# SP's answers to GpSimd's scatters: written out instead of looped, and one scatter more of slack

## The chip, the cores and the metric

The kernel runs on one NeuronCore of a Trainium2 chip. Its engines are TensorE (PE, with its weight loads PEld), VectorE (DVE), ScalarE (ACT), GpSimd (POOL) and SyncE (SP). The metric is the device time of one execution in microseconds. Before the change it is 8769.16 us, the median of three runs (8744.1 to 8783.47).

## The reference

Two layers of a graph transformer over 6250 nodes with 256 features and 200,000 edges, in float32. What is computed, cut to its structure:

```
xn = layernorm(x)
x  = x + graph_attention(xn, src, dst) + linear_attention_block(xn)
x  = x + top_k_ffn(layernorm(x))
xn = layernorm(x)
x  = x + segment_sum((xn @ W)[dst] * edge_weight, by=src) + b + linear_attention_block2(xn)
x  = x + mixture_of_2_of_8_experts(layernorm(x))
```

The first layer's edges come sorted by dst. The second layer sums over the edges by src, and for that the kernel sorts them by src itself.

## The kernel before

The 6250 nodes are 50 blocks of 125 rows; the dense work takes them two blocks at a time, in 25 chunks. The 200,000 edges, padded to 128 x 1564, are records of three floats. The sort by src has two parts. VectorE works out the place of each record (class Places), in batches of columns, between the chunks of dense work. GpSimd then writes each column of 128 records, 12 bytes each, to its places in DRAM with one indirect DMA (line 578). These are the 1564 scatters. They run in three goes, one for each object of the class Turns: "head" (1 turn), "a" beside the dense work of the first layer (18 turns) and "b" beside that of the second (27 turns). A turn is two halves of SLOT = 17 columns. Between "a" and "b" lies the edge attention, and after "b" the edge sums, which gather from the sorted records.

Three queues take part. SP loads the records and positions of a half into one half of a small buffer (lines 547 and 548), after a wait for the 17 scatters of the same half one turn earlier to have landed (semaphores sent). GpSimd waits for the load (filled), does a tiny addition (line 76), and issues 17 scatters.

The change touches the handshake between the two. Ahead of every scatter GpSimd waits for the count seen to reach the scatter's number and adds one to issued (lines 576 and 577). SP answers: it waits for issued to reach the number and adds one to seen (follow, lines 538 and 539). SP starts with AHEAD added to seen, so GpSimd can be AHEAD scatters ahead of SP's answers. In SP's program the answers 4 to 16 of a half come after the wait and the loads of the next half, and the answers 0 to 3 right after the loads of that half. So in every half GpSimd gets no further than scatter 5 until SP has seen the other half landed and has reloaded it.

The dense work of PE, ScalarE and VectorE beside it has no semaphore in common with the scatters within a pass; the stages end when all engines are done. Lines named later: 802, the first matmul group of a chunk in the first layer's second pass, whose end ScalarE's line 907 awaits; 1180 and 1323, the same in the second layer's first pass; 1372, ScalarE's start of a chunk in the second layer's third pass.

Of the kernel before, what the change touches and what calls it, by code (L numbers as in the profile page):

```python
# [35 lines left out]
LAG = 4  # L36
AHEAD = 6
RW = 3
# [6 lines left out]
SLOT = 17  # L45
# [56 lines left out]
def gps_kernel(nc, A, out):  # L102
# [13 lines left out]
    def end_phase():  # L116

        with nc.Block() as block:  # L118
            @block.sync
            def _(sp):  # L120
                for _, s in phase_sems:
                    sp.sem_clear(s)
        while phase_sems:
            phase_sems.pop()[0].__exit__(None, None, None)
# [21 lines left out]
    with ctx:  # L146
# [338 lines left out]
        class Mover:  # L485
# [11 lines left out]
            def sp(self, sp):  # L497
                m = SLOT
                if self.turns:
                    with loop(sp, self.turns) as k:  # L500
                        for h in range(2):
                            cols = bass.ds(k * (2 * m) + (self.at + h * m), m)
                            sp.wait_ge(self.sent[h], k * (16 * m) + self.before)
                            sp.dma_start(slot_rec[:, h, 0:m, :], spill_rec[self.which][:, cols, :]).then_inc(self.filled[h], 16)
                            sp.dma_start(slot_pos[:, h, 0:m], spill_pos[self.which][:, cols]).then_inc(self.filled[h], 16)
# [17 lines left out]

        class Turns:

            AHEAD = 2

            def __init__(self, name, turns):
                self.at, self.turns = moved[0], turns
# [3 lines left out]

            def sp(self, sp, first, n):

                def follow(i, h, a, b):
                    with loop(sp, b - a) as j:
                        sp.wait_ge(self.issued, i * (2 * SLOT) + (h * SLOT + a + 1) + j)
                        sp.sem_inc(self.seen, 1)  # L539

                def turn(i, k):
                    for h in range(2):
                        at = self.at + first * 2 * SLOT + h * SLOT
                        cols = bass.ds(i * (2 * SLOT) + at, SLOT)
                        if not (isinstance(i, int) and self.at + first == 0):
                            sp.wait_ge(sent[h], i * (16 * SLOT) + 8 * (self.at + first * 2 * SLOT))
                        sp.dma_start(slot_rec[:, h, :, :], spill_rec[1][:, cols, :]).then_inc(self.filled[h], 16)
                        sp.dma_start(slot_pos[:, h, :], spill_pos[1][:, cols]).then_inc(self.filled[h], 16)
                        if h:
                            follow(k, 0, 4, SLOT)  # L550
                        elif not (isinstance(k, int) and k == 0):
                            follow(k - 1, 1, 4, SLOT)
                        follow(k, h, 0, 4)

                if first == 0:
                    sp.sem_inc(self.seen, self.AHEAD)
                    turn(0, 0)
                    if n > 1:
                        first = 1
                        with loop(sp, n - 1) as i:  # L560
                            turn(i, i + 1)
                        first = 0
                elif n:
                    with loop(sp, n) as i:
                        turn(i, i + first)
                if first + n == self.turns:
                    follow(self.turns - 1, 1, 4, SLOT)

            def pool(self, pool):

# [1275 lines left out]
        def step(t, s):  # L1846
            return t * RING + s

        def near(t, s, n):

            if isinstance(t, int) and not 0 <= t * RING + s + n < NS:
                return None
            return t + (s + n) // RING, (s + n) % RING
# [5 lines left out]
        def edge_softmax(edge):  # L1859
# [4 lines left out]
            with ExitStack() as c:  # L1864
# [31 lines left out]
                with nc.Block() as block:  # L1896
# [72 lines left out]
                    def _(act):  # L1969
# [19 lines left out]
                        def body(t, s):  # L1989
                            d, x = s % 2, step(t, s)  # L1990
                            if near(t, s, AHEAD):
                                step_records(act, *near(t, s, AHEAD))
                            if near(t, s, 3):
# [8 lines left out]

                        for i in range(AHEAD):
                            step_records(act, 0, i)
# [398 lines left out]
```

## Time and profile before

| | us |
|---|---|
| median of 3 runs | 8769.16 |
| the profiled execution: time, span | 8769.16, 8767.5 |
| PE busy | 5038.2 |
| GpSimd busy | 4719.7 |
| VectorE busy | 3691.2 |
| ScalarE busy | 1848.4 |
| scatters of line 578: busy, GpSimd's idle time ahead of them | 1553.6, 980.3 |

Busy is the time in which an engine executes; idle ahead of a group is how long the engine stood before its instructions, with what ended that wait. "SPq L539" is SP's answer; "issue" means that nothing the profile shows was waited for; "remote" that a semaphore came from something that the profile does not tell. Ends of matmuls are modelled.

### The profile page before, as it was taken

To read this page: it belongs to the slowest core of one execution; us is meant where nothing else is said; L and a number is where in the kernel's file an instruction comes from. 1 tells how busy PE (TensorE), PEld (TensorE's weight loads), DVE (VectorE), ACT (ScalarE), POOL (GpSimd) and SP (SyncE) were. 2 spreads that over 40 slices of the span, in tenths; PEclk is the share of its full clock that TensorE was granted. 3 is DMA by queue.
4 is the path that set the end of the run, shared out by engine and by line. 5 is a ranking of instruction groups with operands and counts; after the bars stand their busy time and mean duration, and the time that the engine had idled before them with its cause. 6 is when DMAs were issued, how large, how long until landed. Compare 5 with 4: busy or idle time off the path is not lost. (4 is left out here: it accounts for less than half of the span.)

```text
span 8767.5 us, 128943 instructions
## 1 busy us (share of the span) xinstructions
PE 5038.2 (57%) x23474; PEld 3903.6 (45%) x23475; DVE 3691.2 (42%) x14369; ACT 1848.4 (21%) x4706; POOL 4719.7 (54%) x5589
## 2 busy tenths in 40 slices
PE   0454465666666666666266565685544444444589
PEld 0343344544444455555145454474333333333367
DVE  7453344444454455555434321353333333333355
ACT  6112232333333333333112121120000000000044
POOL 2576615555555555554655546614666666666600
PEclk9876767787888888888578787797777777777799
DMA  3100003333333233332100010002333333333300
GB/s 83 32 4 6 3 10 87 86 85 84 79 83 83 75 81 81 79 77 65 32 2 3 2 26 9 3 1 57 91 91 91 90 91 91 91 91 90 86 24 18
DMA packets 505323, 495.44 MB, mean 57 GB/s; under 512 B 374863, under 2 KB 402136, under 8 KB 504408
## 3 DMA queue, kind: packets, MB, share of 16 engines
q0 software_dynamic: 200192, 432.72, 18.0%
q1 hardware_dynamic: 154712, 33.52, 2.1%
q10 hardware_dynamic: 150271, 27.46, 1.8%
q8 instruction: 66, 1.08, 0.1%
q14 instruction: 82, 0.66, 0.0%
HBM read 463.03 MB, written 30.23 MB: 56 GB/s over the span
## 5 line engine op out<-in xcount | busy, mean ns | idle before, releaser
L1816 POOL DMA_INDIRECT XN<-table,XN x3128 | 2988.2, 955 | 997.7 <-issue 941.7
L578 POOL DMA_INDIRECT records<-slot_rec,slot_pos x1564 | 1553.6, 993 | 980.3 <-SPq L539 554.6
L2126 PE MATMUL gcn_psE<-XN,gcn_pE 128*125 x3520 | 1114.9, 481 | 1224.9 <-DVE gcn_pE L2142 997.1
L2126 PEld LDWEIGHTS gcn_psE<-XN,gcn_pE 128*125 128x125 f32 x3520 | 823.0, 243 | 1516.8 <-issue 1356.3
L1947 PE MATMUL gat_psE<-XN,gat_pE 128*125 x3520 | 1122.6, 474 | 550.5 <-issue 390.1
L1947 PEld LDWEIGHTS gat_psE<-XN,gat_pE 128*125 128x125 f32 x3520 | 772.3, 231 | 745.0 <-issue 614.0
L76 POOL TENSOR_TENSOR cell<-cell 1x1 int32<-1x1 int32 x874 | 163.7, 187 | 1610.9 <-remote 506.1
L2154 DVE TENSOR_TENSOR X<-X,gcn_psE 125x256 f32 x440 | 184.6, 420 | 1539.9 <-remote 1073.0
L2142 DVE TENSOR_SCALAR gcn_pE<-iota_n,gcn_lk,gcn_rec 128x125 f32<-128x125 f32 x1760 | 501.4, 362 | 16.0
L2208 ACT ACT_TABLE_LOAD x1 | 1.3, 1283 | 2346.4 <-PEq L118 2346.4
L1930 PE MATMUL gat_psS<-XN,gat_kTs 32*125 32x128 f32 x3520 | 257.9, 368 | 295.5 <-DVE gat_df L2045 211.7
L2039 DVE COPY gat_mo<-edge_m 125x1 f32 x440 | 67.8, 154 | 846.3 <-remote 624.7
L2001 ACT ACTIVATE gat_pE<-gat_psP 128x500 f32<-128x500 f32 x440 | 258.2, 587 | 783.1 <-PE gat_psP L1938 476.7
L1180 PE MATMUL b_bank<-room,b_wf 128*128 128x250 f32 x800 | 243.8, 463 | 271.0 <-ACT room L1323 145.3
L1938 PE MATMUL gat_psP<-ident,XN 125*128 125x125 f32 x1760 | 310.9, 306 | 118.2 <-ACT gat_sc L1997 93.6
L2028 DVE TENSOR_SCALAR gat_pen<-gat_psB,iota_p 125x512 f32<-125x512 bf16 x440 | 328.7, 747 | 54.2 <-remote 43.6
L1938 PEld LDWEIGHTS gat_psP<-ident,XN 125*128 125x128 f32 x1760 | 256.7, 165 | 210.9 <-ACT gat_sc L1997 113.1
L1930 PEld LDWEIGHTS gat_psS<-XN,gat_kTs 32*125 32x125 f32 x3520 | 163.2, 216 | 384.9 <-issue 221.2
L1180 PEld LDWEIGHTS b_bank<-room,b_wf 128*128 128x128 f32 x800 | 180.0, 237 | 332.9 <-ACT room L1323 160.2
L2054 DVE SCALAR_TENSOR_TENSOR edge_l<-edge_l,gat_scl,gat_rsl 125x1 f32 x440 | 98.5, 224 | 523.3 <-remote 273.1
L1996 ACT ACTIVATE XN<-XN,gat_nm 125x512 f32<-125x512 f32 x440 | 311.9, 709 | 14.1 <-issue 14.1
L2040 DVE CUSTOM_DVE_ANT_0 XN<-gat_psS,gat_pen 125x512 f32<-125x512 f32 x440 | 304.4, 692 | 0.0
(454 smaller groups left out, 8221.9 us busy)
## 6 DMA issues: line engine op xcount, KB each, us to landing
XN<-table,XN POOLq DMA_INDIRECT x3128
records<-slot_rec,slot_pos POOLq DMA_INDIRECT x1564
XN<-records SPq DMA_DIRECT2D x782, 6.0 KB
gat_rec<-records ACTq DMA_DIRECT2D x440, 6.0 KB
gcn_rec<-records ACTq DMA_DIRECT2D x440, 6.0 KB
table<-XN ACTq DMA_DIRECT2D x5, 1250.0 KB
table<-room ACTq DMA_DIRECT2D x25, 250.0 KB
out_x<-X SPq DMA_DIRECT2D x25, 250.0 KB
```

What stands on the lines that cost most here:

```text
L578: pool.indirect_dma_start(out=rec_d[1], out_offset=bass.IndirectOffsetOnAxis(ap=slot_pos[:, h, j:j + 1], axis=0), in_=slot_rec[:, h, j, :] ...
L1180: last = pe.matmul(psH[i % 2][:, 0:TOK], wf1[:, j, i * P:(i + 1) * P], xT[:, j, :], start=(j == 0), stop=(j == KF - 1))
L1816: pool.indirect_dma_start(out=rows_t[:, s, j, :], out_offset=None, in_=table, in_offset=bass.IndirectOffsetOnAxis(ap=rec_g[:, s, j, 1:2].b ...
L1930: last = pe.matmul(psS[0:B, j, :], kTs[r, d, :], qT[r, d, :], start=True, stop=True)
L1938: last = pe.transpose(psP[:, j * B:(j + 1) * B], pT[:, d, j * P:(j + 1) * P], ident[0:B, 0:B])
L1947: last = pe.matmul(psE[0:B, 0:D], pE[:, d, j * B:(j + 1) * B], rows_t[:, slot_of(g), j, 0:D].rearrange("p a w -> p (a w)"), start=(j == 0) ...
L1996: act.activation(pT[:, d, :], S[:, d, :], ACT.Exp, bias=nm[:, d:d + 1], scale=SC, accum_out=rs[:, d:d + 1])
L2001: act.activation(pE[:, d, :], psP[:, 0:SUB * B], ACT.Copy).then_inc(p_done, 1)
L2028: dve.tensor_scalar(pen[:, d, :], psB[0:B, :], iota_p[0:B, 0:1], -BIG, ALU.not_equal, ALU.mult).then_inc(pen_done, 1)
L2040: st(dve.tensor_tensor_reduce(out=S[:, d, :].rearrange("p (j n) -> p j n", j=SUB), in0=psS[0:B, :, :], in1=pen[:, d, :].rearrange("p (j n) ...
L2126: last = pe.matmul(psE[d][0:B, 0:D], pE[:, d, j, :], rows_t[:, slot_of(g), j, :].rearrange("p a w -> p (a w)"), start=(j == 0), stop=(j == ...
L2142: last = dve.tensor_scalar(pE[:, d, j, :], iota_n[:, :], lk[:, d, j:j + 1], rec_t[:, s, j, 2:3], ALU.is_equal, ALU.mult)
```

## The change

SP's answers are no longer hardware loops but instructions in a row, with the count that each waits for formed from the turn's number and a constant; and AHEAD is 3 instead of 2.

```diff
--- before.py
+++ after.py
@@ -523,7 +523,7 @@
 
         class Turns:
 
-            AHEAD = 2
+            AHEAD = 3
 
             def __init__(self, name, turns):
                 self.at, self.turns = moved[0], turns
@@ -533,9 +533,9 @@
 
             def sp(self, sp, first, n):
 
-                def follow(i, h, a, b):
-                    with loop(sp, b - a) as j:
-                        sp.wait_ge(self.issued, i * (2 * SLOT) + (h * SLOT + a + 1) + j)
+                def follow(i, h, some):
+                    for j in some:
+                        sp.wait_ge(self.issued, i * (2 * SLOT) + h * SLOT + j + 1)
                         sp.sem_inc(self.seen, 1)
 
                 def turn(i, k):
@@ -547,10 +547,10 @@
                         sp.dma_start(slot_rec[:, h, :, :], spill_rec[1][:, cols, :]).then_inc(self.filled[h], 16)
                         sp.dma_start(slot_pos[:, h, :], spill_pos[1][:, cols]).then_inc(self.filled[h], 16)
                         if h:
-                            follow(k, 0, 4, SLOT)
+                            follow(k, 0, range(4, SLOT))
                         elif not (isinstance(k, int) and k == 0):
-                            follow(k - 1, 1, 4, SLOT)
-                        follow(k, h, 0, 4)
+                            follow(k - 1, 1, range(4, SLOT))
+                        follow(k, h, range(4))
 
                 if first == 0:
                     sp.sem_inc(self.seen, self.AHEAD)
@@ -564,7 +564,7 @@
                     with loop(sp, n) as i:
                         turn(i, i + first)
                 if first + n == self.turns:
-                    follow(self.turns - 1, 1, 4, SLOT)
+                    follow(self.turns - 1, 1, range(4, SLOT))
 
             def pool(self, pool):
```

GpSimd's program keeps its order. SP's is shorter in kinds of instructions and has more of them written out. One turn of "a" in SP's queue, from the loads of half 0 to the end of the turn's first answers, before the change; L87 and L99 are the loop, sent the wait for landed scatters, and the wait for a_issued the answer:

```order
L547 ISA [waits sent0]
L547 DMA slot_rec<-spill_rec 128x51
L548 REGISTER_ALU
L548 DMA slot_pos<-spill_pos 128x17
L87 UNCONDITIONAL_BRANCH
L87 ISA
L99 REGISTER_ALU [waits a_issued]
L99 COMPARE_AND_BRANCH
L547 ISA [waits sent1]
L547 DMA slot_rec<-spill_rec 128x51
```

And after it, the same turn from the same load on; x12 and x3 count rows that read alike:

```order
L547 ISA [waits sent0]
L547 DMA slot_rec<-spill_rec 128x51
L548 REGISTER_ALU
L548 DMA slot_pos<-spill_pos 128x17
L538 ISA
L538 REGISTER_ALU [waits a_issued] x12
L538 ISA [waits a_issued]
L538 REGISTER_ALU [waits a_issued] x3
L547 ISA [waits a_issued,sent1]
L547 DMA slot_rec<-spill_rec 128x51
```

The loads and the waits for sent stay where they were. Each answer has now one register instruction and its wait, without the loop's step and branch.

## Rows read from the trace of the kernel before

**Rows 1.** The page's costliest groups: busy us, mean ns, idle us before, releasers.

```profile
L578 POOL DMA_INDIRECT records<-slot_rec,slot_pos x1564 | 1553.6, 993 | 980.3 <-SPq L539 554.6
```

**Rows 2.** Lines: count, ns min/median/max, first and last start; one row of timeline.

```profile
L578 POOL DMA_INDIRECT records<-slot_rec,slot_pos x1564: 955/961/2528, 142.5 to 5741.5; - x196
...
1134.90 0.96 POOL L578 DMA_INDIRECT records<-slot_rec,slot_pos  x1 [0.30 <-issue]
...
L907 ACT ACTIVATE room<-a_bank x25: 590/590/591, 696.3 to 1255.8; 128x500 f32<-128x500 f32 x25
...
L1372 ACT ACTIVATE room<-b_bank x25: 584/588/589, 5347.8 to 5942.0; 128x500 f32<-128x500 f32 x25
```

**Rows 3.** Windows with and without scatters: busy us (x instructions), PE's clock, DMA.

```profile
860.00:1060.00 200.00, 93.16 (x363) 70.39 (x361) 64.80 (x232) 49.45 (x74) 133.99 (x145) 0.71 0.03 3
1150.00:1250.00 100.00, 78.54 (x289) 58.77 (x288) 51.85 (x191) 39.10 (x58) 0.00 (x0) 0.73 0.00 0
4560.00:4630.00 70.00, 70.00 (x334) 59.82 (x334) 56.52 (x217) 25.58 (x54) 0.00 (x0) 0.98 0.00 1
4700.00:4900.00 200.00, 101.18 (x400) 81.49 (x398) 46.48 (x155) 30.03 (x63) 134.96 (x143) 0.74 0.03 3
5060.00:5110.00 50.00, 50.00 (x273) 44.29 (x273) 32.92 (x83) 21.53 (x39) 0.00 (x0) 1.00 0.13 39
5150.00:5300.00 150.00, 77.18 (x325) 62.70 (x325) 6.22 (x9) 25.23 (x45) 96.20 (x106) 0.74 0.09 18
5400.00:5700.00 300.00, 182.43 (x738) 148.42 (x739) 100.61 (x405) 48.77 (x97) 198.03 (x214) 0.77 0.03 3
5760.00:5930.00 170.00, 155.31 (x815) 137.44 (x813) 106.79 (x444) 53.83 (x106) 0.00 (x0) 1.00 0.00 1
```

**Rows 4.** Timeline at 1110 us: start, us, instruction, [idle before <-releaser].

```profile
1103.98 2.15 PE L802 MATMUL a_bank<-room,a_wq 128*128 128x250 f32 x8
...
1109.83 0.96 POOL L578 DMA_INDIRECT records<-slot_rec,slot_pos  x1 [1.19 <-SPq L539]
...
1114.05 0.59 ACT L907 ACTIVATE room<-a_bank 128x500 f32<-128x500 f32 x1 [15.68 <-remote]
```

**Rows 5.** Timeline at 1200 us, without scatters.

```profile
1202.66 1.86 PE L802 MATMUL a_bank<-room,a_wq 128*128 128x250 f32 x8
...
1204.55 0.59 ACT L907 ACTIVATE room<-a_bank 128x500 f32<-128x500 f32 x1 [4.71 <-PE a_bank L802]
```

**Rows 6.** Timeline at 4750 us, PE, GpSimd and ScalarE.

```profile
4745.85 0.58 PE L1180 MATMUL b_bank<-room,b_wf 128*128 128x250 f32 x2 [0.92 <-issue]
...
4766.21 1.41 POOL L578 DMA_INDIRECT records<-slot_rec,slot_pos  x1 [0.30 <-issue]
...
4767.26 0.47 ACT L1323 ACTIVATE room<-b_bank,b_bf 128x250 f32<-128x250 f32 x1 [25.50 <-remote]
```

**Rows 7.** SP's compare-and-branch of its loops, ns min/median/max.

```profile
L99 SPq COMPARE_BRANCH  x1726: 1/43/1388, 141.8 to 8762.2; - x192
```

**Rows 8.** Timeline at 866 us.

```profile
866.66 0.96 POOL L578 DMA_INDIRECT records<-slot_rec,slot_pos  x1 [2.12 <-SPq L539]
...
868.84 0.59 ACT L907 ACTIVATE room<-a_bank 128x500 f32<-128x500 f32 x1 [14.29 <-remote]
```

**Rows 9.** Timeline of GpSimd, its three long holds.

```profile
415.82 0.97 POOL L578 DMA_INDIRECT records<-slot_rec,slot_pos  x1 [32.50 <-SPq L539]
...
4645.75 0.96 POOL L578 DMA_INDIRECT records<-slot_rec,slot_pos  x1 [91.05 <-SPq L539]
...
5120.53 0.96 POOL L578 DMA_INDIRECT records<-slot_rec,slot_pos  x1 [125.56 <-SPq L539]
```

**Rows 10.** GpSimd's waits (us in total, times, longest); SP's loads (KB, us to landing).

```profile
POOL cell L76 <- DMA slot_pos<-spill_pos: 51.5, 2, 39.5
...
slot_pos<-spill_pos SPq DMA_DIRECT2D x92, 8.5 KB, 1.8
```

**Rows 11.** Timeline of ScalarE, two more starts of line 907.

```profile
1083.02 0.59 ACT L907 ACTIVATE room<-a_bank 128x500 f32<-128x500 f32 x1 [15.31 <-remote]
...
1140.12 0.59 ACT L907 ACTIVATE room<-a_bank 128x500 f32<-128x500 f32 x1 [8.68 <-PE a_bank L802]
```

## The prediction

> **What bounds the kernel now.** I began with the page: its 40 slices and its costliest groups. The span is 8767.5 us; this execution's time is 8769.2 us, which is also the median of the three runs shown, so 1.7 us lie around the span and sum and median need no conversion. The chain of waits on the page covers only the last stage, so it says nothing of the stretches that the change touches. The changed code paces one thing: the 1564 scatters of records that GpSimd issues (line 578), up to 1135 us into the span and again from 4171 to 5742 us. They are busy 1553.6 us, and GpSimd stands idle 980.3 us ahead of them, 554.6 us of it put down to SP's answers of line 539 [rows 1].
>
> Next I asked whether GpSimd's end sets a stage's end. It does not. In the first layer the last scatter starts at 1134.9 us and the activations of line 907, one for each iteration, go on to 1255.8 us; in the second layer the last scatter starts at 5741.5 us and line 1372 goes on to 5942.0 us [rows 2]. So GpSimd is off the chain that ends either stage. What ends them is PE, ScalarE and VectorE handing 25 chunks round.
>
> Then I compared this chain with and without scatters beside it, in windows chosen inside one pass each [rows 3]. Matmuls per microsecond, with scatters against without: first layer, second pass 363/200 = 1.82 against 289/100 = 2.89, a ratio r of 0.63; second layer, first pass 400/200 = 2.00 against 334/70 = 4.77, r 0.42; its second pass 325/150 = 2.17 against 273/50 = 5.46, r 0.40; its third 738/300 = 2.46 against 815/170 = 4.79, r 0.51. The granted clock (a share of 2.4 GHz) differs too, 0.71 to 0.77 against 0.98 to 1.00 in the second layer; but in the first it is 0.71 against 0.73 and the ratio is still 0.63, so the clock is not the main cause. The cause shows in the timeline: PE's matmuls of line 802 end at 1106.1 us, and ScalarE, which waits only for them, starts line 907 at 1114.05 us, "remote" [rows 4]; without scatters the same step takes 1202.66 + 1.86 = 1204.52 to 1204.55 us [rows 5]. In the second layer the gap is 21 us (PE done at 4746.43 us, ScalarE at 4767.26 us) [rows 6]. What PE posts is late while GpSimd scatters. SP suffers as well: a compare-and-branch of its loops takes 43 ns at the median and up to 1388 [rows 7].
>
> What the scatters cost now: they run for T = 1553.6 + 980.3 - 249 (three long holds, below) = 2285 us, 1.46 us each. With r about 0.49, the mean of the four ratios, they take (1 - 0.49) x 1.46 = 0.75 us apiece from the others, 1564 x 0.75 = 1170 us in all. That is an upper reading, since the head's 34 scatters have little beside them. A change of a tenth in this price outweighs anything else here.
>
> **The change, part by part.** (1) The hardware loops on SP go: one answer was a wait with its increment, an add, a compare-and-branch and the loop's register step, four instructions; it becomes the wait and at most one register step. (2) AHEAD goes from 2 to 3: GpSimd may be one scatter further ahead of SP. The DMAs of SP (92 + 92 loads) and their place in the sequence stay, and so do GpSimd's instructions. Nothing is removed from PE, ScalarE or VectorE.
>
> What this takes from GpSimd's idle time: of 980.3 us, 1564 x 0.30 = 469 us is the least gap, seen ahead of most scatters [rows 2, 6]. Three long holds come from VectorE's positions, for which SP waits, and not from the handshake: 125.6, 91.1 and 32.5 us, 249 us [rows 9]. 980 - 469 - 249 = 262 us are short holds, such as the 1.19 and 2.12 us ones [rows 4, 8]. SP, when it is stalled, takes up to about 0.7 us or more for each of its instructions [rows 7]; with half of them and one scatter more of slack I let 200 of the 262 us go. The bounds are 100 (the hold after SP's wait for the other half remains) and 262. SP's queue behind the waits holds only the two loads of the next half; they may come a little earlier, and the 17 scatters of the other half, 22 us and more, hide their landing. So the loads are worth nothing either way; with this cover gone they would cost 92 x 1.8 us, the landing time, at most [rows 10].
>
> In the second layer 91 and 126 us of GpSimd's time are waits for VectorE's positions. A GpSimd that is faster by some 60 us before each reaches these waits earlier and stands longer. This costs nothing and hands the others some time alone.
>
> So GpSimd's own time shrinks by about 200 us, hidden. What reaches the end is how fast the other engines progress meanwhile. With W the others' work alone, the stages last T + (W - rT). Shortening T by 200 us gives 200 us back and loses what the others had done in them. The trace has no long stretch of scatters without holds, so this is bounded from both sides: at best r stays 0.49 and 200 x (1 - 0.49) = 102 us are gained. At worst progress is made only in the holes between scatters. Over the passes of [rows 3] holes are about 0.34 of the time (GpSimd is busy 134 of 200 us, 135 of 200, 96 of 150 and 198 of 300), and progress 0.49, which is 0.49/0.34 = 1.44 us of the others' work for each microsecond of hole. 200 us of holes less lose 288 and gain 200: 88 us slower.
>
> I take the second. The holds are not random: they come when SP itself is stalled, that is, when what PE posts is late too; the handshake is a valve that throttles GpSimd exactly then. In [rows 4] ScalarE is released at 1114.05 us, after a hole of 1.19 us, in [rows 8] at 868.84 us after one of 2.12 us. Against it: in [rows 6] the release at 4767.26 us came beside a scatter that had only the least gap, 0.30 us, ahead of it. I put the price at 80 us: 8769 + 80 = 8849, say 8850 us, 0.9% slower.
>
> SP's branches show the spread of [rows 7], and the instructions that replace them are fewer. The Trainium skill ("Runtime: NRT & Kernel Launch", section on instruction fetch mechanics) says that runtime control flow is expensive and that kernels prefer to be unrolled. By that rule the written-out answers are a plain gain and the time is that of the third case below; the trace agrees that SP's branches can be slow. But a quicker SP is here also a looser hold on GpSimd.
>
> **The rivals.** *Every scatter has a fixed price (no change).* If a scatter takes 0.75 us from the others however densely it comes, 1564 scatters take the same 1170 us and the time stays at 8769. For it: in the four windows with scatters GpSimd is busy 64 to 67% of the time, and the matmul rate is 1.8 to 2.5 in four different passes, though alone it is 2.9 to 5.5 [rows 3]; that looks like a fixed allotment beside each scatter. Against: it leaves unexplained why releases follow holes. It also covers that the edits do nothing: GpSimd's last scatter would then start near 1135 and 5742 us again. Range 8730 to 8810.
>
> *The pace of the others does not depend on the density (faster).* Three cases are told apart by what denser scatters do, and this is the third. Then 200 us less of scattering are worth 102 us: 8667, and 8718 for 100 us, 8635 for 262. For it: line 907 starts at 1083.02, 1114.05 and 1140.12 us, iterations of 31 and 26 us [rows 4, 11], and the longer one had the hole of 1.19 us in it, which gave no help that shows. Against: PE's posts are late only while scatters run, so more of them should hurt more.
>
> *The valve is what holds the stages together (much slower).* The forecast's mechanism in full strength: if the pace falls from 0.49 to 0.36, 2285 us of scattering become 2085 and do 751 instead of 1120 us of the others' work, 369 - 200 = 169 us slower: 8938. The sign turns at r = (1120 - 200)/2085 = 0.44: below it the change is a loss, above it a gain. I count it with the forecast, as its upper end.
>
> **How the numbers follow.** What can be told from no change here is about 0.5%, 44 us. Slower, by hole-fed progress: 0.43. Fixed price: 0.30. Pace independent of density: 0.27. The likeliest gives 8850; its own range is 8800 to 8950. So faster 0.27, same 0.30, slower 0.43; what the fixed price case spills over the 0.5% on either side the others spill into it. The range that leaves 2 in 10 out is 8680 to 8950: half of the third case, whose bounds are 8635 and 8718, lies in it.
>
> **What would show it.** GpSimd's idle time ahead of line 578 falls from 980 to about 780 us, or stays near 980 if VectorE's holds take it up; the share put down to SP shrinks but for two holds of over 91 and 126 us. The last scatter of the first layer starts some 60 to 90 us before 1135. Line 907's last start is later than 1255.8 us if I am right, and matmuls for each microsecond beside scatters drop below 1.8 to 2.5; they stay if the pace is independent. If the end of either layer moves earlier, the forecast is wrong in its sign; if GpSimd's idle time does not fall, step one is wrong.

## The result, and the profile after

The changed kernel takes 9115.27 us (median of 4 runs, 9109.55 to 9116.47) against 8773.19 us of the kernel before beside it (8744.1 to 8783.47): a ratio of 1.0383, 95% interval 1.0357 to 1.0409. It is slower, as forecast, but by four times as much, and outside the range given.

| | before | after |
|---|---|---|
| span of the profiled execution, us | 8767.5 | 9118.2 |
| mean granted clock of TensorE | 0.788 | 0.770 |
| busy us of PE / DVE / ACT / POOL | 5038 / 3691 / 1848 / 4720 | 5043 / 3692 / 1841 / 4694 |
| last start of line 907 / of line 1372, us | 1255.8 / 5942.0 | 1392.9 / 6296.2 |

No engine has more work. The span is 350.7 us longer, and line 1372's last start is 354.2 us later [rows 2]: all of it has been lost by then, 137.1 us of it by line 907's last start in the first layer. What comes after line 1372's last start takes the same time (2825.5 us before, 2822.0 now).

The page of after, its row of the scatters (busy us, mean ns, idle us before and what ended it):

```profile
L578 POOL DMA_INDIRECT records<-slot_rec,slot_pos x1564 | 1540.0, 985 | 1071.3 <-SPq L539 626.5
```

The lines of after (count, ns min/median/max, first and last start):

```profile
L578 POOL DMA_INDIRECT records<-slot_rec,slot_pos x1564: 952/958/2531, 142.6 to 5968.8; - x196
...
L907 ACT ACTIVATE room<-a_bank x25: 588/588/589, 794.3 to 1392.9; 128x500 f32<-128x500 f32 x25
...
L1372 ACT ACTIVATE room<-b_bank x25: 582/587/588, 5715.3 to 6296.2; 128x500 f32<-128x500 f32 x25
```

GpSimd's idle time rose, from 980.3 us [rows 1] to 1071.3. The timeline of after shows where: the three long holds (in brackets, the idle us before a scatter) are longer.

```profile
431.98 0.96 POOL L578 DMA_INDIRECT records<-slot_rec,slot_pos  x1 [52.27 <-SPq L539]
...
4839.32 0.96 POOL L578 DMA_INDIRECT records<-slot_rec,slot_pos  x1 [134.24 <-SPq L539]
...
5366.36 0.95 POOL L578 DMA_INDIRECT records<-slot_rec,slot_pos  x1 [181.87 <-SPq L539]
```

They were 32.50, 91.05 and 125.56 us [rows 9]. Without them the scatters took 1553.6 + 980.3 - 249 = 2285 us before and take 1540.0 + 1071.3 - 368 = 2243 us now. GpSimd gained 42 us, not 200.

The windows of after, one in each pass and beside scatters (length, then busy us and instructions of PE, PEld, DVE, ACT, POOL, then PE's clock and the DMA):

```profile
860.00:1060.00 200.00, 65.83 (x227) 48.81 (x226) 43.00 (x159) 31.05 (x47) 131.59 (x144) 0.60 0.03 3
4900.00:5100.00 200.00, 73.50 (x280) 58.72 (x279) 37.82 (x124) 20.78 (x44) 136.19 (x146) 0.66 0.03 3
5400.00:5600.00 200.00, 78.05 (x282) 62.12 (x282) 4.84 (x7) 20.79 (x37) 132.80 (x145) 0.64 0.07 13
5720.00:5920.00 200.00, 75.51 (x294) 60.59 (x292) 29.94 (x121) 19.35 (x38) 133.75 (x146) 0.65 0.03 3
```

Here is the loss. TensorE starts 1.14, 1.40, 1.41 and 1.47 matmuls per microsecond; before it was 1.82, 2.00, 2.17 and 2.46, and 2.89, 4.77, 5.46 and 4.79 without scatters [rows 3]. The ratio r of with to without fell from 0.63, 0.42, 0.40, 0.51 (mean 0.49) to 0.39, 0.29, 0.26, 0.31 (mean 0.31). GpSimd's scatters are hardly denser: 144 to 146 in 200 us, where it was 141 to 145. The sum closes to a tenth: the scatters took 2285 x (1 - 0.49) = 1165 us from the others before, and take 2243 x (1 - 0.31) = 1548 us now, 383 us more, against 351 measured.

One piece of the second layer's first pass in the timeline of after (start, us, instruction, idle before it and what ended it):

```profile
5099.61 1.85 PE L1180 MATMUL b_bank<-room,b_wf 128*128 128x250 f32 x8
...
5117.65 0.95 POOL L578 DMA_INDIRECT records<-slot_rec,slot_pos  x1 [0.30 <-issue]
5120.36 0.96 POOL L578 DMA_INDIRECT records<-slot_rec,slot_pos  x1 [1.76 <-remote]
5123.15 0.96 POOL L578 DMA_INDIRECT records<-slot_rec,slot_pos  x1 [1.83 <-SPq L539]
...
5136.57 0.83 ACT L1323 ACTIVATE room<-b_bank,b_bf 128x250 f32<-128x250 f32 x2 [42.10 <-remote]
...
5137.09 2.45 PE L1180 MATMUL b_bank<-room,b_wf 128*128 128x250 f32 x5 [35.63 <-ACT room L1323]
```

TensorE is done with this chunk at 5099.61 + 1.85 = 5101.46 us. ScalarE waits for nothing else and starts at 5136.57 us, 35.1 us later; TensorE then waits for ScalarE. Between them GpSimd scattered, with two stops of 1.8 us. Before, the delay of this step in [rows 6] was 21 us, and the longest of line 1323 in that trace 23.9 us (TensorE done at 4819.24 us, ScalarE at 4843.13 us). The waits of ScalarE (line, waited for, us in total, times, longest) say the same: the longest is 47.2 us now, 27.6 before.

```profile
ACT room L1323 <- remote: 371.3, 24, 47.2
```

What TensorE's neighbours post to each other is hardly late in these passes. Behind the same kind of wait in the first layer, line 907 (ScalarE) starts at 1028.61 us, and then all goes hand in hand:

```profile
1030.51 0.62 ACT L909 ACTIVATE room<-room 128x500 f32<-128x500 f32 x1
...
1031.16 0.68 DVE L1003 SCALAR_TENSOR_TENSOR room<-a_bank,room 128x500 f32<-128x500 f32 x1 [34.09 <-issue]
...
1031.90 2.12 PE L812 MATMUL a_bank<-a_kvd,room 128*125 128x132 f32 x8 [30.43 <-issue]
```

ScalarE ends at 1031.13, VectorE starts 0.03 us later, ends at 1031.84, and TensorE starts 0.06 us later. The semaphore events in the trace of after say the same of the window 860 to 1060 us, as far as they are recorded: 18 of TensorE's 21 come over 0.5 us after the instruction that posts them, 12 of VectorE's 62 (by 1.2 us at most) and none of ScalarE's 16. SP is slow too: each of its waits and register instructions takes up to 1.4 us.

### The profile page after: what moved, and what is told of

It reads as the page before. It is cut to its first block and busy times, and to the rows that moved or that the text cites. A ratio compares the mean times of both kernels' runs of the same rounds, so it can differ in the third digit from the quotient of the medians.

```text
span 9118.2 us, 125529 instructions
## 1 busy us (share of the span) xinstructions
PE 5042.9 (55%) x23474; PEld 3911.4 (43%) x23475; DVE 3691.8 (40%) x14369; ACT 1841.3 (20%) x4706; POOL 4694.4 (51%) x5589
## 5 line engine op out<-in xcount | busy, mean ns | idle before, releaser
L578 POOL DMA_INDIRECT records<-slot_rec,slot_pos x1564 | 1540.0, 985 | 1071.3 <-SPq L539 626.5
L1947 PE MATMUL gat_psE<-XN,gat_pE 128*125 x3520 | 1142.1, 480 | 541.0 <-issue 361.6
L1180 PE MATMUL b_bank<-room,b_wf 128*128 128x250 f32 x800 | 224.1, 440 | 320.8 <-ACT room L1323 176.4
```

Of the source, the lines that this page charges most:

```text
L578: pool.indirect_dma_start(out=rec_d[1], out_offset=bass.IndirectOffsetOnAxis(ap=slot_pos[:, h, j:j + 1], axis=0), in_=slot_rec[:, h, j, :] ...
L1180: last = pe.matmul(psH[i % 2][:, 0:TOK], wf1[:, j, i * P:(i + 1) * P], xT[:, j, :], start=(j == 0), stop=(j == KF - 1))
L1947: last = pe.matmul(psE[0:B, 0:D], pE[:, d, j * B:(j + 1) * B], rows_t[:, slot_of(g), j, 0:D].rearrange("p a w -> p (a w)"), start=(j == 0) ...
```

## The experiments

A "stop" below is idle time of GpSimd between two scatters beyond the usual 0.30 us. Ratios are to the kernel before, run beside each kernel on the same chip, with 95% intervals; that kernel's own median was 8780 to 8860 us there, so times of different groups compare by their ratios.

### Which part of the change costs the time

The two parts apart. AHEAD = 3 alone, in the kernel before:

```diff
-            AHEAD = 2
+            AHEAD = 3
```

> The kernel before with AHEAD = 3 alone; SP's answers stay hardware loops. If the slack does it (GpSimd gets one scatter further before SP's stall holds it, so fewer holes among the scatters), most of the 342 us come back here: 8950 to 9120 us. If the written-out answers do it (a quicker SP holds GpSimd less often), it stays within 50 us of 8773. If the two only work together, 8800 to 8900.

Measured: 8847.78 us, ratio 0.9986 [0.9961, 1.001]; the kernel before took 8859.97 us beside it. The written-out answers alone (the diff of the change, with AHEAD left at 2):

> The changed kernel with AHEAD = 2: written-out answers alone. If the slack does it, 8720 to 8820 us. If the quicker SP does it, 8950 to 9120 us, with fewer than the 219 holes of 0.6 us and more that the kernel before has among its scatters. A fixed price for each scatter would give 8773 in both.

Measured: 9189.85 us, ratio 1.0364 [1.0312, 1.0415]. The whole loss is in the written-out answers, which leave 146 stops of 0.6 to 8 us among the scatters in place of 219. AHEAD = 3 does nothing.

AHEAD was then moved further, the loops kept: to 1, and to 17, with which GpSimd needs no answer within a half.

> The kernel before with AHEAD = 1: GpSimd may not issue a scatter before SP has answered the last one. By the theory of holes the scatters take longer, but the others progress more beside them: 8550 to 8750 us. If what counts is how long the scatters last in all, or their count, it is 8773 or slower.

> The kernel before with AHEAD = 17: GpSimd is held only by loads and landings, hardly ever by SP's answers. By the theory of holes this is the worst of the four, 9200 to 9500 us, with PE's posts late by up to a whole half (22 us) and more. If the pace of the others did not depend on holes it would be the fastest, near 8650.

Measured: AHEAD 1 gives 0.9972 [0.995, 0.9994]; AHEAD 17 gives 1.0228 [1.0174, 1.0283]. Both missed what I expected: AHEAD 1 brought next to nothing (its scatters have 215 stops of 0.6 to 8 us, no more than before), and AHEAD 17 cost less than forecast. Without its holds within a half GpSimd makes things worse, but a stop is left at the end of most halves. The timeline of the kernel with AHEAD 17:

```profile
5028.72 0.96 POOL L578 DMA_INDIRECT records<-slot_rec,slot_pos  x1 [0.30 <-issue]
5031.92 0.69 SPq L547 DMA_DIRECT2D slot_rec<-spill_rec  x1
5032.65 0.33 SPq L548 DMA_DIRECT2D slot_pos<-spill_pos  x1
5034.55 0.18 POOL L76 TENSOR_TENSOR cell<-cell 1x1 int32<-1x1 int32 x1 [4.87 <-DMA slot_pos<-spill_pos]
```

SP, slow with its loops, issues the next half's loads only at 5031.92 us, so GpSimd stops for 4.87 us. Is it SP's slowness, then, or the form of its stream? Three kernels: the changed one with its waits doubled, the changed one with AHEAD 17, and one with no reports and answers at all.

```diff
                         sp.wait_ge(self.issued, i * (2 * SLOT) + h * SLOT + j + 1)
+                        sp.wait_ge(self.issued, i * (2 * SLOT) + h * SLOT + j + 1)
+                        sp.wait_ge(self.issued, i * (2 * SLOT) + h * SLOT + j + 1)
                         sp.sem_inc(self.seen, 1)
```

> The changed kernel (answers written out, AHEAD 3), but with the wait for each scatter's report written three times before each answer, so that SP again spends several instructions on an answer, as the loop did. Theory 1 (SP's slowness was what made GpSimd stop often, and each stop lets late reports of TensorE through): the ratio to the kernel before goes back towards 1.00, at most 1.015, GpSimd's idle time before the scatters falls below 1050 us and the number of stops of 0.6 to 8 us rises from about 140 towards 220. Theory 2 (the written-out stream itself, its length or how it is fetched, delays the others): the ratio stays at 1.036 or rises, since the stream is longer still.

Measured: 9087.82 us, ratio 1.0294 [1.0251, 1.0336]. Only one of the two added waits shows in the trace as an instruction of its own (1564 of them), so SP executes about three instructions for an answer, between the changed kernel's two and the loop's four. None of theory 1's three marks came: the ratio is above 1.015, GpSimd's idle time before the scatters is 1090 us, and the stops of 0.6 to 8 us are 145, hardly more than the change's 139. So the edit did not bring the stops back, and it decides nothing between the two theories. That the ratio moved by 0.009 towards the kernel before, with a longer stream, speaks a little against theory 2.

```diff
-            AHEAD = 3
+            AHEAD = 17
```

> The changed kernel with AHEAD 17, so that GpSimd never waits for an answer within a half of 16 scatters, while SP's written-out answers stay. Theory 1 (SP's form acts only through holding GpSimd): the time of the looped kernel with AHEAD 17, ratio 1.023, within 0.005. Theory 2 (the written-out stream acts by itself): clearly above it, 1.035 or more.

Measured: 9278.06 us, ratio 1.0523 [1.049, 1.0557]. By what I had written this was for theory 2. It need not be: the looped kernel with AHEAD 17 has the stop of about 5 us in most of its 92 halves (67 of 3 to 8 us), and here, with the quicker SP, 14 such stops are left. I had taken the two for alike in GpSimd's stops, and they are not. Stops put in on purpose, below, decide between the theories.

```diff
-                            pool.wait_ge(self.seen, i * (2 * SLOT) + h * SLOT + j + 1)
-                            pool.sem_inc(self.issued, 1)
```

(and on SP the answers with them)

> The kernel before without any reports and answers between GpSimd and SP within the halves: GpSimd never waits for SP there, and SP executes none of the 16 waits and increments of a half. Theory 1 (only GpSimd's stops matter): ratio 1.02, as AHEAD 17 with the loop (1.023). Theory 3 (the traffic of reports and answers itself costs the others something, whoever waits): clearly below 1.02, 1.00 or less.

Measured: 9534.06 us, ratio 1.0809 [1.0776, 1.0841]. I had expected 1.02 or less. Without SP's stream, written out or looped, the time is the longest of all, and the stops of 0.6 to 8 us add up to the least (112 of them, 134 us). The answers' worth is that they stop GpSimd. Two windows, the first in a search by VectorE and TensorE just before the second layer's first pass, the second in that pass:

```profile
4600.00:4800.00 200.00, 3.49 (x12) 2.97 (x12) 22.71 (x141) 0.00 (x0) 145.30 (x159) 0.50 0.04 3
5130.00:5330.00 200.00, 37.19 (x99) 24.50 (x99) 9.61 (x31) 5.73 (x12) 147.95 (x161) 0.53 0.04 3
```

and some of its timeline in the first of them:

```profile
4751.87 0.58 PE L1151 MATMUL b_bank<-b_cnt,ones 125*125 125x3 f32 x2 [15.52 <-remote]
...
4760.82 0.08 DVE L1441 DVE_READ_ACCUMULATOR b_tot<-b_v,b_cand 125x1 f32 x1
...
4768.67 0.58 PE L1151 MATMUL b_bank<-b_cnt,ones 125*125 125x3 f32 x2 [16.22 <-remote]
...
4769.29 0.22 DVE L1449 TENSOR_SCALAR_CACHE_REDUCE b_ge<-b_bank,b_kk 125x3 f32<-125x3 f32 x1 [8.38 <-issue]
...
4786.17 0.58 PE L1151 MATMUL b_bank<-b_cnt,ones 125*125 125x3 f32 x2 [16.92 <-remote]
```

In 200 us TensorE runs 12 matmuls, two every 17 us or so, and its clock is 0.50, the lower of its two levels (1.2 of 2.4 GHz), while GpSimd scatters 159 times. The kernel before takes the same step (line 1155 there) in 2.7 us, also beside scatters:

```profile
4301.80 0.58 PE L1155 MATMUL b_bank<-b_cnt,ones 125*125 125x3 f32 x2 [2.12 <-DVE b_tot L1445]
...
4304.54 0.58 PE L1155 MATMUL b_bank<-b_cnt,ones 125*125 125x3 f32 x2 [2.16 <-DVE b_tot L1445]
```

The engines have next to nothing to compute here; they wait for reports, and these are not TensorE's. TensorE waits only for VectorE's line 1441, which is done at 4760.90 us, and starts at 4768.67, 7.8 us later; TensorE is done at 4769.25, and VectorE starts line 1449 at 4769.29. So VectorE's reports can be late too. In the pass itself (the second window) TensorE runs 0.50 matmuls per microsecond.

### Stops of GpSimd, put in on purpose

The kernel before, with GpSimd waiting for all its scatters to land after every fourth one:

```diff
                                 in_=slot_rec[:, h, j, :], in_offset=None).then_inc(sent[h], 16)
+                            if j % 4 == 3:
+                                pool.wait_ge(sent[h], i * (16 * SLOT) + (8 * self.at + 16 * (j + 1)))
```

> The kernel before, with GpSimd also waiting after every fourth scatter until all scatters of the half so far have landed, some 4 deliberate stops per half of 16. Theory 1 in the form that the number of stops counts (each lets the late reports of TensorE through): TensorE's work beside the scatters goes faster than in the kernel before, its rate beside them above 0.63, 0.42, 0.40 and 0.51 of that without; the scatters' own time grows by about 2 us per stop, 4 x 61 x 2 = 490 us of page time, and the ratio is 0.98 to 1.00. Rival (the stops only cost GpSimd time, the others gain nothing): ratio above 1.02.

Measured: 8633.98 us, ratio 0.9789 [0.976, 0.9818]. A window of the second layer's first pass:

```profile
4350.00:4550.00 200.00, 196.11 (x933) 166.34 (x932) 148.96 (x553) 70.07 (x148) 116.53 (x118) 0.99 0.03 3
```

and two scatters in the timeline of the first layer's second pass:

```profile
905.03 0.95 POOL L578 DMA_INDIRECT records<-slot_rec,slot_pos  x1 [2.02 <-SPq L539]
906.29 0.95 POOL L578 DMA_INDIRECT records<-slot_rec,slot_pos  x1 [0.30 <-issue]
```

4.67 matmuls per microsecond, against 4.77 with no scatter at all [rows 3]: with a stop of about 2.0 us after every four scatters the others run at full pace beside them. The stop is longer than the landing. By the trace's semaphore events the scatter ahead of it, from 902.06 to 903.01 us, has landed at 904.15, 1.1 us after its end; the rest of the stop is GpSimd's way to its next scatter. (The Trainium skill, "DMA: Bandwidth & Descriptors", in the section on the anatomy of a DMA on GpSimd's path, gives some 2.0 us of fixed time for one such transfer; the 2.1 us from this scatter's start to its landing agree.) Now the scatters set the end: they last until 1299.3 and 5819.3 us, while the activations that the kernel before has in lines 907 and 1372 start for the last time at 942 and 5530 us. The same stops in the changed kernel:

> The changed kernel (written-out answers, AHEAD 3) with GpSimd also waiting after every fourth scatter until all of the half's so far have landed. Theory 1 (the written-out answers cost time only because GpSimd stops less often): with stops of its own the ratio to the kernel before is that of the looped kernel with the same stops, 0.979, within 0.005. Theory 2 (the written-out stream costs time of its own): 1.00 or more.

Measured: 8584.01 us, ratio 0.9772 [0.9749, 0.9795], equal to the looped kernel's 0.9789. With these stops the written-out stream costs nothing of its own that shows. Whether such stops do as well without any reports and answers was not measured. Fewer stops, after every fifth and every eighth scatter of a half:

> The kernel before with a stop after every fifth scatter of a half (3 stops in 17 scatters instead of 4). With 4 stops TensorE's passes were done at 942 and 5530 us, long before the scatters (1299 and 5819), so that the scatters set the end of each stage. Theory 1 (each stop lets the late reports through, and costs GpSimd about 1.75 us): the scatters take some 160 us less, the passes some more, ratio to before 0.965 to 0.978. Rival (the gain hangs on stops as dense as every fourth): ratio 0.98 to 1.00.

> The kernel before with a stop after every eighth scatter of a half (2 stops in 17 scatters). Theory 1: about 320 us less of stops than with 4, the passes slower than with 4 and faster than before, ratio 0.96 to 0.985. Rival as for 3 stops: 0.99 to 1.01, since the kernel before already has 219 stops of 0.6 to 8 us of its own.

Measured: 8440.08 us, 0.9613 [0.9585, 0.9641]; and 8285.76 us, 0.9447 [0.9417, 0.9477]. Both rivals fell, and both are better than I gave them. In the second the others keep 774/200 = 3.87 matmuls per microsecond in the second layer's first pass (window 4250 to 4450 us), and the scatters end at 1164 and 5468 us, nearer to the last starts of the same activations (1056 and 5430 us).

This broke theory 1 as I had it. By number and length of stops of 0.6 to 8 us, counted from the starts of all scatters, the kernel before has 219 with 321 us and the one with stops after every eighth 197 with 422 us; so small a difference is not likely to make 5.5%. Two accounts were considered: that a run of scatters without a stop must be short (A), or that a stop must last until all has landed (B). Four kernels:

> The changed kernel (written-out answers, AHEAD 3), with GpSimd waiting after every eighth scatter of a half until all so far have landed. If the written-out answers cost time only through GpSimd's rarer stops, the ratio to the kernel before is that of the looped kernel with these stops, 0.945, within 0.006. If SP's stream costs time by itself: 0.96 or more.

Measured: 8318.17 us, 0.9426 [0.9375, 0.9478], again the looped kernel's value: the expected mark for a stream that costs time by itself, 0.96 or more, is not reached.

The additions of the next kernel (cut: the count that line 76 waits for at the start of a half is changed to fit):

```diff
+                            if j % 8 == 7:
+                                for r in range(7):
+                                    settle(pool, cell[0:1, 0:1], self.settled, i * 30 + (15 * h + (j // 8) * 7 + 1 + r))
```

> The kernel before, with GpSimd doing seven additions on one cell, one after the other, after every eighth scatter: a pause of about 2 us in which it issues no transfer and waits for no landing. If any pause of that length lets the others through: ratio 0.94 to 0.96, like the wait for landing (0.945). If the wait for the landing itself, or GpSimd's being idle, is what counts: 0.98 or more.

Measured: 8377.66 us, 0.9482 [0.9437, 0.9528]. GpSimd is at work in this pause of some 2.4 us and waits for no landing, and it does as well. It need not be idle; but in 2.4 us its scatters have landed all the same.

> The kernel before with a stop until landing after the 6th and the 12th scatter of a half: as many stops as after every eighth (2 in 17 scatters), in runs of 6, 6 and 5 instead of 8, 8 and 9. Account A (the others stand from about the sixth scatter on): the passes run nearly as with 3 stops (rate beside scatters 0.8 to 1.0), scatters end at the same times as with every eighth, and the ratio is 0.935 to 0.945. If only the number of stops counts: 0.945, as every eighth, and the same rates.

Measured: 8530.48 us, 0.9648 [0.96, 0.9696], worse than every eighth, and 662/200 = 3.31 matmuls per microsecond. My expectation had the runs wrong: a half has 17 scatters and the next half follows at once, so stops after the 6th and 12th leave runs of 6 and of 5 + 6 = 11, and those after the 8th and 16th runs of 8 and 9. With as many stops, it is the kernel with the longer run that loses.

> The kernel before, with three additions on one cell after every fourth scatter, a pause of about 1 us, half of that to the landing. Account A (a short run of scatters is enough, any pause clears the backlog): others at nearly full rate beside the scatters, scatters some 350 us shorter than with four stops until landing, ratio 0.93 to 0.95. Account B (a pause has to last until the last scatter has landed, about 2 us): the others' rate hardly better than before, ratio 0.98 to 1.02.

Measured: 8380.02 us, 0.9487 [0.9442, 0.9531]. A pause in its timeline:

```profile
902.89 0.96 POOL L578 DMA_INDIRECT records<-slot_rec,slot_pos  x1 [0.30 <-issue]
903.88 0.70 POOL L76 TENSOR_TENSOR cell<-cell 1x1 int32<-1x1 int32 x3
905.22 0.98 POOL L578 DMA_INDIRECT records<-slot_rec,slot_pos  x1 [0.64 <-SPq L539]
```

and two windows, one in each layer:

```profile
650.00:850.00 200.00, 151.34 (x660) 115.52 (x661) 120.75 (x435) 86.94 (x132) 148.76 (x224) 0.85 0.03 3
4300.00:4500.00 200.00, 198.89 (x959) 169.76 (x958) 150.65 (x540) 74.13 (x156) 152.11 (x214) 1.00 0.03 3
```

The three additions and what follows them make a pause of 1.4 us (903.85 to 905.22), and the others run at 4.80 matmuls per microsecond, full pace. I had taken this pause for shorter than the landing, and it is not: by the semaphore events the scatter that ends at 903.85 has landed at 904.99 us, 0.2 us before the next one starts. So this does not tell A from B. That GpSimd need not wait for the landing is shown; that a pause would do that ends before the landing is not.

Two more kernels. Three additions after scatters 6, 12 and 17 of a half, so that no run is longer than 6; and one addition after every fourth:

> The kernel before, with three additions on one cell (a pause of about 1.5 us) after scatters 6, 12 and 17 of each half, so that no run is longer than 6 across the boundary either. If the length of the longest run counts, the others keep 0.8 to 1.0 of their rate beside the scatters, where stops after scatters 6 and 12 alone (longest run 11) left 0.60, 0.73, 0.62, 0.55 and 0.66; scatters some 100 us shorter than with pauses after every fourth, ratio 0.93 to 0.945. If not: rates as with stops after 6 and 12, ratio 0.96.

> The kernel before, with one addition on one cell after every fourth scatter, a gap of some 0.5 us in place of 0.30 before the next scatter. If any short gap were enough: scatters 230 us shorter than with three additions, others at full rate, ratio 0.92 to 0.94. If a pause needs more than the scatters' own gaps of up to 0.6 us, of which the kernel before has many without help: 0.98 to 1.00.

Measured: 8250.41 us, 0.9411 [0.9367, 0.9455], with 892/200 = 4.46 matmuls per microsecond; and 8736.59 us, 0.9948 [0.9928, 0.9969]. A short gap in the timeline of the latter:

```profile
4714.14 0.96 POOL L578 DMA_INDIRECT records<-slot_rec,slot_pos  x1 [0.30 <-issue]
4715.13 0.18 POOL L76 TENSOR_TENSOR cell<-cell 1x1 int32<-1x1 int32 x1
4715.47 0.98 POOL L578 DMA_INDIRECT records<-slot_rec,slot_pos  x1 [0.16 <-issue]
```

and a window of the second layer's first pass:

```profile
4700.00:4900.00 200.00, 122.42 (x472) 96.80 (x472) 59.04 (x196) 36.32 (x76) 145.86 (x176) 0.76 0.03 3
```

The first of these scatters ends at 4715.10 us, so this gap is 0.37 us. That is also the median of the gaps with one addition, so they came out shorter than the 0.5 us I had meant, hardly longer than the usual 0.30. They leave 2.36 matmuls per microsecond, near the 2.00 of the kernel before, and those of 1.4 us give 4.80. The length that a gap needs lies somewhere between 0.37 and 1.4 us, and the landing, 1.1 us after a scatter's end, lies between them too: account B stands untested. It can't be the whole account, since in [rows 6] a report came beside a scatter with only the least gap ahead of it.

### All runs beside each other

The third column counts, from the starts and lengths of the 1564 scatters in each trace, those that stand seventh or later in a run without a gap of 0.6 us or more; both limits were chosen after the runs. The fourth is from one window of 150 or 200 us in the second layer's first pass, and another window can differ: with stops after the 6th and 12th, 4250 to 4450 us gives 2.95.

| kernel | ratio | seventh or later | matmuls per us |
|---|---|---|---|
| no reports and answers | 1.081 | 1067 | 0.50 |
| written out, AHEAD 17 | 1.052 | 1025 | 1.17 |
| the change (written out, AHEAD 3) | 1.038 | 971 | 1.40 |
| written out, AHEAD 2 | 1.036 | 967 | 1.36 |
| written out, waits doubled | 1.029 | 903 | 1.36 |
| loops, AHEAD 17 | 1.023 | 1007 | 1.88 |
| before (loops, AHEAD 2) | 1 | 706 | 2.00 |
| loops, AHEAD 3 / AHEAD 1 | 0.999 / 0.997 | 649 / 657 | 1.91 / 2.38 |
| one addition after every 4th | 0.995 | 717 | 2.36 |
| stops after the 6th and 12th | 0.965 | 425 | 3.31 |
| stop after every 8th, looped / written out | 0.945 / 0.943 | 436 / 429 | 3.87 / 4.07 |
| seven additions after every 8th | 0.948 | 426 | 3.83 |
| stop after every 5th | 0.961 | 85 | 4.59 |
| three additions after 6th, 12th, 17th | 0.941 | 0 | 4.46 |
| three additions after every 4th | 0.949 | 0 | 4.80 |
| stop after every 4th, looped / written out | 0.979 / 0.977 | 0 | 4.67 / 4.82 |

In rough order the ratio follows the count down to the stops after every eighth. Loops with AHEAD 17 stand out (their stops are few but about 5 us long), and the count does not tell 706 from 650 (ratios 1 and 0.998) or stops after the 6th and 12th from those after every eighth (425 and 436, ratios 0.965 and 0.945). So the count is a summary and not a law. With counts of 85 or less the others are at or near full pace, and more or longer stops only lengthen the scatters.

## Why the prediction was right or wrong

*What bounds the kernel.* Right: GpSimd is off the chain, the others' progress beside the scatters is the price, and what TensorE reports is late in the passes. The 4.67 to 4.82 matmuls per microsecond with stops after every fourth show that nearly the whole price is avoidable in that pass, and that it isn't work that the engines share. Reports are not late from TensorE alone, as the kernel without answers shows (7.8 us from VectorE). And SP's branches are no slower than its other instructions: in the trace of the kernel before its waits of line 539 take up to 1409 ns and its additions of line 99 up to 1385, against 1388 for the compare-and-branch [rows 7].

*The step "200 of the 262 us of short holds go".* Wrong, by a factor of five: the scatters' time T fell by 42 us, 28 of them from short holds (262 to 234 us) and 14 from the scatters' own length. The long holds I subtracted as if they were given grew by 119 us, since the passes that SP waits for in them became slower themselves; and the short holds of the quicker SP were fewer and longer, 139 of 0.6 to 8 us in place of 219. I also let AHEAD have a share in this; alone it does nothing.

*The term of the others' progress.* This is where the forecast missed the time. I priced progress by the total of the holes, 1.44 us of work for each microsecond. By that, 42 us of holes less lose 60 and give 42 back: 18 us, and the time would be 8787 us. Measured was a loss of 346 us by the medians. So the term that failed is progress fed by the total of the holes. At nearly the same density of scatters, 144 to 146 in 200 us, r fell from 0.49 to 0.31. It is not the total of the holes that feeds the others: the looped kernel with AHEAD 17 has more of them than the kernel before (435 us of stops of 0.6 to 8 us against 321) and is slower. What counts is how long GpSimd goes on without a stop that is long enough: 706 scatters stood seventh or later in a run, now 971.

*The direction and its reason.* The handshake as a valve that throttles GpSimd: the runs bear this out. The kernels that weaken it so that clearly fewer than 219 stops are left (AHEAD 17 with loops, the change, AHEAD 17 written out, no answers: 96, 139, 156 and 112) are all slower, by 2.3 to 8.1%; AHEAD 1 and 3 with loops leave the stops and the time as they were. That its holds come exactly when TensorE's reports are late was not shown, and is not needed: stops at fixed places do better. In part the right sign was luck. With step one as measured, the sum gives 18 us, which is no change, and the reason for 80 us was 200 us of holes that did not go. The rival "the valve is what holds the stages together" gave 8938 us and a new pace of 0.36; the pace measured was 0.31, the time 9115. That rival had the size of the fall nearly right; but its fall came with denser scatters, T at 2085 us, and the density hardly changed (T 2243 us). It is the length of the runs that the sum had no term for.

*Fixed price for each scatter, and pace independent of density.* Both gone: the price of a scatter goes from nearly nothing (stops after every fourth, 118 scatters in 200 us) to 1.1 of the 1.24 us that each takes (no answers: 161 in 200 us, and 0.50 of 4.77 matmuls per microsecond). In the change it rose from 0.75 to 0.99 us at the same density.

*The rule on unrolling.* The prediction took from the Trainium skill ("Runtime: NRT & Kernel Launch", section on instruction fetch mechanics) that kernels prefer to be unrolled, by which written-out answers were a plain gain here. With stops of GpSimd's own, looped and written-out answers give the same time: 0.9789 and 0.9772, 0.9447 and 0.9426, the intervals overlapping. SP's quicker stream bought nothing that shows, and in the change it cost the valve. The measurement decides: 1.0364 for the written-out answers alone.

*The signs I named.* GpSimd's idle time did not fall to 780 but rose to 1071, so "step one is wrong" was the right reading. The first layer's last scatter came 7 us later (1142.1 us) instead of 60 to 90 earlier. Line 907's last start and the matmuls per microsecond moved as forecast for a loss.

## What to carry to other kernels

When GpSimd issues many small transfers beside other work, look first at how long after TensorE's last matmul its consumer starts, and count how many transfers GpSimd issues without a gap. Here a pause of about 1.4 us after at most six scatters kept the others near full pace and took 5.9% off the kernel, the best of the spacings tried; more stops than the others need only lengthen the transfers. And a slow handshake may be doing useful work as a throttle: put the throttle in on purpose before making the handshake fast.

## What was unexpected in the hardware

- Reports of TensorE came up to 35.1 us late (line 1323 at 5136.57 us) while GpSimd scattered, though in the same kernel, beside scatters at 1031 us, a chain from ScalarE over VectorE to TensorE took 0.03 to 0.06 us a step. With next to no stops VectorE's reports were late as well, by 7.8 us at 4768.67 us, and TensorE ran 12 matmuls in 200 us.
- The price is not in proportion: runs of 4 or 5 scatters cost the others nearly nothing (4.80 of 4.77 matmuls per microsecond), runs of 8 and 9 a fifth (3.87), runs of 6 and 11 three tenths (3.31).
- A pause that clears it need not be a wait for the transfers: 1.4 us with additions on one cell does as well as a wait for the landing, which makes a stop of 2.0 us. Both outlast the landing, 1.1 us after a scatter's end. A gap of 0.37 us hardly helps.
- The granted clock falls with the waiting: 0.66 in the change, 0.74 before, 1.00 with three additions after every fourth, in windows of the same pass. Within one pass it is high where TensorE seldom waits and lower where it waits much. How much of the loss is the clock's was not separated.
- What inside the chip holds the reports back is not settled. The runs show that it comes with GpSimd's scatters and that it grows with the length of their runs. Whether GpSimd's issuing does it or the transfers' own traffic they don't tell, since each pause that helped rested both. The Trainium skill ("SBUF — State Buffer", section on SBUF's two separate sides) says that compute engines and DMA don't contend for its ports. The lengths of the matmuls of line 1180 in the kernel before (ns min/median/max) agree, the first row beside scatters and the second without: the medians are 1 ns apart, and what is late is the report. Without answers, though, TensorE itself is held as well: at 5150.22, 5153.02 and 5155.82 us it starts one matmul each, with nothing between them that the profile shows it to wait for.

```profile
L1180 PE MATMUL b_bank<-room,b_wf x184: 371/374/786, 4699.3 to 4888.2; 128*128 128x250 f32 x184
...
L1180 PE MATMUL b_bank<-room,b_wf x154: 372/373/626, 4559.7 to 4629.9; 128*128 128x250 f32 x154
```
